# A transformer kernel on eight cores: the attention normalisation in halves of the tokens, the start rearranged, and a new instruction order

### What is the reference?

```python
def _L0_attn_ref(hidden_states, Wq, bq, Wk, bk, Wv, bv, Wo, bo, ln_w, ln_b):
    mu = jnp.mean(hidden_states, axis=-1, keepdims=True)
    var = jnp.mean(jnp.square(hidden_states - mu), axis=-1, keepdims=True)
    x = (hidden_states - mu) * jax.lax.rsqrt(var + EPS_LN) * ln_w + ln_b
    q = _l2norm((x @ Wq + bq).reshape(B, S, NH, HD))
    k = _l2norm((x @ Wk + bk).reshape(B, S, NH, HD))
    v = (x @ Wv + bv).reshape(B, S, NH, HD)
    state = q
    for _ in range(2):
        sim = jnp.einsum('bqhd,bkhd->bqhk', state, k)
        att = jax.nn.softmax(sim, axis=-1)
        state = jnp.einsum('bqhk,bkhd->bqhd', att, v)
    return hidden_states + state.reshape(B, S, H) @ Wo + bo

x = L0_attn_hidden_states                                   # (16, 512, 128)
x = x + 0.5 * _L0_ffn_ref(_layernorm(x), ...)               # x W^T + b + (x V) C^T
x = x + _L0_attn_ref(_layernorm(x), ...)                    # 16 heads of 8
x = x + 0.5 * _L0_ffn_ref(_layernorm(x), ...)
x = x + 0.5 * _L1_ffn_ref(_layernorm(x), ...)               # 8 experts, top 2, and a shared one
x = x + _L1_attn_ref(_layernorm(x), ...)                    # block mask
x = x + 0.5 * _L1_ffn_ref(_layernorm(x), ...)
```

### What does the change do?

The first attention's statistics, aggregation and inverse roots are made for two token chunks at a time, so that the first half starts after the first half of the feed-forward sum is added (a new semaphore, `ffn_half`), and the evictions of `p0_qkv` wait for the half that they need. The zeroing of later buffers on POOL, before one step at the head of its order, is split in two and placed behind `ffn_bias` and `p0_res`. The bias fold `refold` 2 on TensorE is placed behind the first `ffn_y`. The load of the low-rank weights (`loads[1]`) moves from the SP queue to the ACT queue. The planner's free time of TensorE starts at 850 ns instead of 400, `LONELY` is 717 instead of 463, among ready steps of an engine it now takes the longest tail of those that can start within `PATIENCE` ns of the earliest, and all values of `HURRY` are new, so that the order changes throughout.

```diff
--- before.py
+++ after.py
@@ -49,10 +49,11 @@
 DRAINED, WEIGHTS = 100, 107
 SCORE, AGAIN = 320, 335
 WARM = 222
-PE_START, QUIET = 400, 15000
+PE_START, QUIET = 850, 15000
 WATCHED, ENOUGH = 3400, 0.42
-LONELY = 463
+LONELY = 717
 BIAS = {"full": 100, "row": 100, "col": 100}
+PATIENCE = {"pe": 2, "act": 62, "dve": 36, "pool": 659, "sp": 447}
 
 WORK = {"st": 54, "sm": 54, "pv": 854, "ffn_y": 854, "o_y": 854, "m_logits": 60, "m_gu": 854, "m_up": 854, "m_down": 1920,
         "p0_qkv": 640, "p1_qkv": 640, "m_gt": 40, "m_bc": 400, "fold": 500, "refold": 500, "spread": 300, "warm": 213}
@@ -64,7 +65,8 @@
     "refold": (("pe", 640), ("act", 500)),
     "spread": (("pe", 500), ("act", 700)),
     "prep": (("act", 450),),
-    "zero": (("pool", 3700),),
+    "zero 0": (("pool", 1650),),
+    "zero 1": (("pool", 2200),),
     "masks": (("pool", 6600),),
     "load": (("sp", 1600),),
     "weights 0": (("sp", 500),),
@@ -78,8 +80,8 @@
     "ffn_bias": (("pool", 1270),),
     "ffn_y": (("pe", 890), ("dve", 525)),
     "ffn_rest": (("dve", 520),),
-    "p0_stats": (("dve", 850),),
-    "p0_aggr": (("dve", 300), ("pool", 2150)),
+    "p0_stats": (("dve", 440),),
+    "p0_aggr": (("dve", 160), ("pool", 1480)),
     "p0_xt": (("pe", 436), ("act", 480)),
     "p0_res": (("pool", 4600),),
     "p0_qkv": (("pe", 645), ("dve", 655)),
@@ -129,98 +131,101 @@
 }
 
 HURRY = {
-    ('di', 0, 0): -30200, ('di', 0, 1): 2100, ('di', 0, 2): 6400, ('di', 1, 0): -13800, ('di', 1, 1): -200,
-    ('di', 1, 2): 18800, ('di', 1, 3): 1200, ('divide', 0, 1): 14300, ('divide', 0, 2): -37700,
...
+    ('di', 0, 0): 43200, ('di', 0, 1): -100, ('di', 0, 2): -3900, ('di', 0, 3): 42400, ('di', 1, 0): -600,
+    ('di', 1, 1): 15200, ('di', 1, 2): -10000, ('di', 1, 3): -300, ('divide', 0, 3): 20200,
...
 }
 
 
@@ -236,7 +241,7 @@
 
 def parts_of(key):
 
-    return PARTS[f"{key[0]} {key[1]}" if key[0] in ("uts", "weights") else key[0]]
+    return PARTS[f"{key[0]} {key[1]}" if key[0] in ("uts", "weights", "zero") else key[0]]
 
 
 class Plan:
@@ -341,6 +346,7 @@
         while todo:
             best = None
             rows_from = []
+            choices = {engine: [] for engine in ready}
             for node in ready["pe"]:
                 if MODE.get(node[0][0]) == "row" and not node[1] and queues_next(queues, taken, node):
                     c = node[0][0]
@@ -374,9 +380,12 @@
                             for t in rows_from[1:4]:
                                 if start < t <= start + LONELY and t <= dry:
                                     start = t
-                    rank = (start - hurry, -tail[node])
-                    if best is None or rank < best[0]:
-                        best = rank, node, engine, start
+                    choices[engine].append((start - hurry, -tail[node], node, start))
+                if choices[engine]:
+                    soon = min(c[0] for c in choices[engine]) + PATIENCE[engine]
+                    first, late, node, start = min((c for c in choices[engine] if c[0] <= soon), key=lambda c: (c[1], c[0]))
+                    if best is None or (first, late) < best[0]:
+                        best = (first, late), node, engine, start
             assert best, "the steps wait for each other"
             _, node, engine, start = best
             key, i = node
@@ -486,12 +495,13 @@
     t.step("prep", after=[("weights", 2)])
     t.step("refold", 1, after=[("fold", 0)])
     t.step("spread", 0, after=[("weights", 3)])
-    t.step("refold", 2, after=[("weights", 2)])
+    t.step("refold", 2, after=[("weights", 2), (("ffn_y", 0, 0), "pe")])
     t.step("refold", 3, after=[("refold", 2), ("prep",), ("fold", 0)])
     t.step("spread", 1, after=[("weights", 4), ("p0_hi", 0, 1)])
     for i in range(4, 10):
         t.step("refold", i, after=[("weights", 4), ("p0_hi", 0, 1), ("refold", i - 1)])
-    zero = t.step("zero")
+    t.step("zero", 0, after=[("ffn_bias", 0, 0)])
+    zero = t.step("zero", 1, after=[("zero", 0), ("p0_res", 1)])
     masks = t.step("masks", after=[("weights", 4), ("p0_hi", 0, 1)])
 
 
@@ -510,13 +520,14 @@
 
         x = ("ffn_rest", b, 0)
         before = [("p0_op", b - 1, NG - 1, 1)] if b else []
-        t.step("p0_stats", b, after=[x])
-        t.step("p0_aggr", b, after=[("p0_stats", b)])
+        for half in range(2):
+            t.step("p0_stats", b, half, after=[x if half else (("ffn_y", b, 0), "dve")])
+            t.step("p0_aggr", b, half, after=[("p0_stats", b, half), ("p0_aggr", b, 0) if half else None])
         t.step("p0_xt", b, after=[x])
-        t.step("p0_res", b, after=[(("p0_xt", b), "pe"), ("p0_aggr", b)])
+        t.step("p0_res", b, after=[(("p0_xt", b), "pe"), ("p0_aggr", b, 1)])
         for tc in range(TC):
             t.step("p0_qkv", b, tc, after=[("p0_xt", b), ("refold", 3)] + before + [(("p0_qkv", b, tc - 1), "pe")] * (tc > 0),
-                   part_after=[("dve", ("p0_aggr", b))])
+                   part_after=[("dve", ("p0_aggr", b, tc // 2))])
             t.step("p0_squares", b, tc, after=[("p0_qkv", b, tc), ("p0_squares", b, tc - 1) if tc else None])
         for half in range(2):
             t.step("p0_sums", b, half, after=[("p0_squares", b, 2 * half + 1), ("p0_sums", b, 0) if half else ("p0_qkv", b, TC - 1)])
@@ -606,7 +617,7 @@
                                                       (turned, "pe") if turned else None] + sums[-1:]))
         copied.append(t.step("uts", *own, after=[sums[-1], state] + copied[-1:]))
         if kind == "S1":
-            t.step("divide", b, g, after=[("uts",) + own, zero])
+            t.step("divide", b, g, after=[("uts",) + own, ("zero", 0)])
             state = t.step("state", b, g, after=[("divide", b, g)])
         else:
             t.step("turn", *own, after=[("uts",) + own])
@@ -720,7 +731,7 @@
                                "st_ready exp_done pv_done ut_copied sm_ready sm_read "
                                "state_turned state_done o_added "
                                "ffn_var ffn_r ffn_biased ffn_done "
-                               "p0_var m_var p0_r p0_res p0_squared p0_first p0_lo_first p0_first_dup p0_hi p0_lo p0_dup "
+                               "ffn_half p0_var m_var p0_r p0_res p0_squared p0_first p0_lo_first p0_first_dup p0_hi p0_lo p0_dup "
                                "p1_var p1_r p1_res p1_hi p1_lo p1_dup v_moved "
                                "zeroed_first zeroed_rest masked prep m_r m_shifted m_exped m_indexed m_gated m_ranked summed gates_out m_xe m_tanh")
         o_part = [[ctx.enter_context(nc.semaphore(f"o{a}_part{b}")) for b in range(NB)] for a in range(2)]
@@ -824,7 +835,7 @@
             def weights(n, i):
 
 
-                for dst, source in loads[i] if i in (1, 3, 4) else ():
+                for dst, source in loads[i] if i in (3, 4) else ():
                     sp.dma_start(dst, source).then_inc(loaded[i], 16)
 
             def load(n, b):
@@ -1141,7 +1152,7 @@
 
         @block.scalar
         def _(act):
-            for i in (0, 2):
+            for i in (0, 1, 2):
                 for dst, source in loads[i]:
                     act.dma_start(dst, source).then_inc(loaded[i], 16)
 
@@ -1358,17 +1369,17 @@
 
             summed = {}
 
-            def sums(b, stats):
-
-                for tc in range(TC):
+            def sums(b, stats, chunks=range(TC)):
+
+                for tc in chunks:
                     ins = nc.vector.bn_stats(stats[:, tc, :], tok(b)[:, tc, :])
                 ins.then_inc(sem["summed"], 1)
                 summed["all"] = summed[id(stats)] = summed.get("all", 0) + 1
 
-            def aggregate(mv, stats):
+            def aggregate(mv, stats, chunks=range(TC)):
 
                 dve.wait_ge(sem["summed"], summed[id(stats)])
-                for tc in range(TC):
+                for tc in chunks:
                     ins = nc.vector.bn_aggr(mv[:, tc, :], stats[:, tc, :])
                 return ins
 
@@ -1387,7 +1398,7 @@
                 dve.wait_ge(sem["ffn_r"], n + 1)
                 dve.wait_ge(sem["ffn_biased"], n + 1)
                 dve.wait_ge(*filled(key))
-                add_ffn(b, k, 0, 2)
+                add_ffn(b, k, 0, 2).then_inc(sem["ffn_half"], 1)
 
             def add_ffn(b, k, first, end):
 
@@ -1405,14 +1416,14 @@
                 dve.wait_ge(*read(key))
                 dve.sem_inc(sem["ffn_done"], 1)
 
-            def p0_stats(n, b):
-
-                dve.wait_ge(sem["ffn_done"], no[("ffn_y", b, 0)] + 1)
-                sums(b, p0_st)
-
-            def p0_aggr(n, b):
-
-                aggregate(p0_mv, p0_st).then_inc(sem["p0_var"], 1)
+            def p0_stats(n, b, half):
+
+                dve.wait_ge(sem["ffn_done" if half else "ffn_half"], no[("ffn_y", b, 0)] + 1)
+                sums(b, p0_st, range(2 * half, 2 * half + 2))
+
+            def p0_aggr(n, b, half):
+
+                aggregate(p0_mv, p0_st, range(2 * half, 2 * half + 2)).then_inc(sem["p0_var"], 1)
 
```

(75 more changed lines are left out.)

### What does the profiler show before the change?

The page is one execution under the profiler, slowest core; times in us unless marked ns, Lnnn a source line. Parts: engine busy times, 40 slices in busy tenths (PEclk is TensorE's granted clock), DMA queues, the critical chain, the costliest instruction groups (busy, mean ns, idle before and its releaser), DMA issues.

```text
span 412.3 us, 7090 instructions; the slowest of 8 cores (409.8 to 412.3 us)
## 1 busy us (share of the span) xinstructions
PE 398.6 (97%) x2544; PEld 203.9 (49%) x2544; DVE 312.1 (76%) x723; ACT 280.4 (68%) x558; POOL 104.1 (25%) x137
## 2 busy tenths in 40 slices
PE   8889999999999999999999999999999999999996
PEld 7674334434343443338553553385545534348546
DVE  3481899898788876897948999849898999354571
ACT  2349999899999989443498755307988777952220
POOL 8556520000000133330400234404000322224440
PEclk9999999999999999999999999999999999999999
DMA  6400000000000000500010004000100040000500
GB/s 134 159 1 2 1 2 0 2 1 2 2 0 2 0 2 2 154 0 2 5 25 1 2 2 154 0 2 9 22 2 1 2 150 6 2 0 3 178 0 27
DMA packets 9587, 10.91 MB, mean 26 GB/s; under 512 B 5529, under 2 KB 8249, under 8 KB 9426
## 3 DMA queue, kind: packets, MB, share of 16 engines
q1 hardware_dynamic: 9266, 10.14, 8.5%
q10 hardware_dynamic: 288, 0.33, 0.4%
HBM read 9.30 MB, written 0.57 MB: 24 GB/s over the span
## 4 chain that ended last, share of the span: by engine, by line
PE 69%; DVE 16%; DMA 5%; POOL 3%; ACT 3%; issue 2%; DVEq 0%; ACTq 0%; POOLq 0%
PE ps L1042 17%; PE ps L1114 12%; PE ps L1024 10%; PE ps L893 9%; PE ps L1133 7%; PE ps L1062 7%; DVE shift L1540 5%; DMA G<-gates_dram 4%; PE ps L887 3%; PE ps L900 2%; ACT probs L1239 1%; POOL xe L1790 1%; DVE qk L1421 1%; DMA gates_dram<-gT 1%; PE ps L950 1%
## 5 line engine op out<-in xcount | busy, mean ns | idle before, releaser
L1239 ACT ACTIVATE probs<-ps 128x512 f32<-128x512 f32 x384 | 203.8, 629 | 47.2 <-PE ps L1024 46.0
L1540 DVE TENSOR_REDUCE shift<-ps 128x1 f32<-128x512 f32 x256 | 161.6, 681 | 17.8 <-PE ps L1062 15.1
L1042 PE MATMUL ps<-probs,v 128*32 128x512 f32 x768 | 101.2, 604 | 1.2 <-ACT probs L1239 0.7
L1024 PE MATMUL ps<-qT,kT 32*128 32x512 f32 x384 | 92.6, 490 | 0.0
L1062 PE MATMUL ps<-kT,qT 32*128 32x512 f32 x256 | 73.7, 490 | 0.1
L1114 PE MATMUL ps<-xe,w_sb 128*128 128x512 f32 x144 | 68.4, 607 | 2.0 <-POOL xe L1790 1.8
L1024 PEld LDWEIGHTS ps<-qT,kT 32*128 32x128 f32 x384 | 38.3, 181 | 55.6 <-ACT probs L1239 30.7
L1790 POOL TENSOR_TENSOR xe<-xT_m,G 128x512 f32<-128x512 f32 x36 | 45.7, 1272 | 66.2 <-PE ps L1114 40.3
L1062 PEld LDWEIGHTS ps<-kT,qT 32*128 32x128 f32 x256 | 29.6, 181 | 39.2 <-issue 13.8
L1314 ACT ACTIVATE hid<-ps 128x512 f32<-128x512 f32 x36 | 21.7, 602 | 32.1 <-PE ps L1114 32.1
L1114 PEld LDWEIGHTS ps<-xe,w_sb 128*128 128x128 f32 x144 | 24.5, 189 | 32.6 <-issue 18.1
(11 more groups left out here) (173 smaller groups left out, 385.6 us busy)
## 6 DMA issues: line engine op xcount, KB each, us to landing
G<-gates_dram SPq DMA_DIRECT2D x8, 768.0 KB, 6.7
w_sb<-in_w SPq DMA_DIRECT2D x1, 1152.0 KB, 8.6
w_sb<-in_w SPq DMA_DIRECT2D x1, 576.0 KB, 9.7
v<-v_tok SPq DMA_DIRECT2D x32, 18.0 KB, 1.9
X<-in_x SPq DMA_DIRECT2D x2, 256.0 KB, 4.5
out<-X SPq DMA_DIRECT2D x2, 256.0 KB, 4.4
wqkv<-in_wqkv ACTq DMA_DIRECT2D x1, 192.0 KB, 5.0
wqkv<-in_wqkv SPq DMA_DIRECT2D x1, 192.0 KB, 4.4
```

What stands on the lines that cost most here:

```text
L1024: nc.tensor.matmul(bank, kT[b][rows, g * S + kc * P:g * S + (kc + 1) * P], qT[b][rows, g * S:(g + 1) * S], start=True, stop=True).then_inc ...
L1042: ins = nc.tensor.matmul(bank[ROWS * j:ROWS * (j + 1), :], v[:, at:at + ROWS], probs[:, n % QUADS, j, :], start=(kc == 0), stop=(kc == TC ...
L1239: nc.scalar.activation(probs[:, quad % QUADS, lane[key], :], side_bank(key), ACT.Exp).then_inc(sem["exp_done"], 1)
L1540: nc.vector.tensor_reduce(negative[:, tc, at:at + 1], side_bank(key), AX_X, ALU.max, negate=True).then_inc(sem["sm_read"], 1)
```

### How fast was the old version?

| What | Value |
|---|---|
| time, median of 3 runs | 414.3 us (414.02 to 414.31) |
| profiled execution, its own time | 414.11 us |
| its span, slowest core (core 5) | 412.3 us; all cores 409.8 to 412.3 us |
| PE busy | 398.6 us (97%) |
| DVE busy | 312.1 us (76%) |
| ACT busy | 280.4 us (68%) |
| POOL busy | 104.1 us (25%) |
| granted TensorE clock, all cores | 1.0 |

### Did it help?

Change in run time: +1.5%.

The changed kernel takes 420.58 us (median, 417.49 to 421.99) against 414.3 us before: ratio 1.0148, 95% interval 1.0113 to 1.0183, so slower by about 6 us. The forecast was 410.8 us, with a range up to 415.3. In some executions of these kernels, of the kernel before too, several cores of a die drop together to a clock of 0.82 to 0.97 and the time reaches 432 to 462 us; the ratios, and what is said of single cores, leave those executions out.

What follows compares the result with a forecast made beforehand. Behind the head TensorE was taken as nearly always busy (59.51 of 60 us), ScalarE 57.22. Head savings of 0.8, 1.7 and about 1 us, together 3.5, with a neutral order, took 414.3 to 410.8 us, range 406.5 to 415.3.

Steps and rivals of the forecast that it cites:

- The head, said to gain 3.5 us: Work up to the first scores: three savings, all on the serial chain, together 3.5 us.
- Fewer dummies at the start: Start of TensorE: 450 ns more in the planner's start drops about two of sixteen dummies, estimated at 0.8 us.
- The bias fold behind the feed-forward product: TensorE's head: two matmul groups of 0.91 us leave the chain ahead of the feed-forward addition, about 1.7 us saved.
- Statistics and roots in halves: First attention: first roots overlap VectorE's second half, so the first eviction comes about 1 us sooner.
- the right wait, the projection on TensorE: First projected chunk: eviction then waits for transpose and projection instead of all roots, which come about 1 us sooner.
- The new order, taken as neutral: Behind the head: the new order feeds TensorE and ScalarE as tightly as the old, counted as no change.
- The head's gain was to move the end by as much: Behind the head: work is not made less, so the 3.5 us earlier start moves the end by about as much.
- The way named for the other side: Long stretch: TensorE or ScalarE idles 5 us or more in sum, ending near 416 us; slower overall given 0.2.

### Why was the prediction wrong?

**The main cause of the outcome.** The changed kernel took 420.6 us instead of 414.3 because its new order makes TensorE stand still for 0.85 us at about 42.4 us, in a stretch from which two weight folds and a bias spread have been moved away (they now run between 64 and 76 us). In the profiled execution the granted clock then falls on four of the eight cores: on the slowest it is 0.50 instead of 1.00, 1.2 instead of 2.4 GHz, from about 44.2 to 57.9 us, and in the mildest case for 3.4 us. Three to six cores lost clock in each of the six executions, and the slowest core sets the time. Filling the standstill with four dummy matmuls brought every core back to 0.999 or 1.000 and the time to 416.5 us. Moving the waiting pair of score matmuls one place later, with no work added, did the same: 416.1 us. These two are 1.6 and 1.7 us slower than the kernel before, timed in their own sessions, so about 4.6 of the 6.3 us go with the clock; the changed kernel was not timed again in those sessions. A standstill of 1.28 us built into the kernel before left the clock up in five of six executions and cost about 1.3 us by medians, so a standstill by itself is not enough. What in the new stretch makes the difference was not tried.

On the two levels: the Trainium skill, page "TensorE: Matmul & The Clock Gate", section "What's actually happening", says that a gate sets the rate by how busy TensorE has been recently, and that the throttled state is the default. The traces agree: half the rate comes behind a standstill, and the clock stays up where the standstill is filled or shortened. On what it costs, the Trainium skill's section "HAM oscillation — how this bites in real kernels" of that page tells of matmuls that run slow behind a gap; here a projection went from 0.91 to 1.65 us. The gaps told of there are waits for a DMA, longer than the matmuls between them; here 0.85 us was followed by the fall, and 1.28 us in another order, in five of six executions, by none.

**The head, said to gain 3.5 us: two terms right, one wrong.** The head is the work up to the first probabilities, the exponentials of the first scores. Fewer dummies at the start, sized at 0.8 us, gave 0.66 (6.71 to 6.05). The bias fold behind the feed-forward product, sized at 1.7, gave 1.66, as the difference: the addition started 2.32 us earlier, dummies included. Statistics and roots in halves were sized at 1 us and gave nothing: with the standstill filled, the kernel took 416.5 us with halves and 416.2 with all four chunks at once in the same order, and from the addition to the first eviction of a projected chunk it is 4.92 us in both, as before the change. The prediction had the right wait, the projection on TensorE, but took it to come about 1 us ahead of the old roots, as it did in the old order. In the new one the projection starts 3.87 us behind the start of the addition instead of 2.73 (10.74 to 14.61, 13.06 to 15.79): dummies stand on TensorE ahead of the transposes, and the fold of the projection weights, which the same change places later, is ready only at 14.55 us. The first roots had been done at 14.48 us. Between the slowest cores the head gained 2.57 us, from 30.37 to 27.80 us for the first probabilities; core by core 2.4 us in the mean.

**The new order, taken as neutral: this is the step that failed.** The head's gain was to move the end by as much, since TensorE was busy 59.5 of 60 us behind it. The rows showed how tight the old order was; they said nothing of the new one, and the whole order was new. Its larger cost is the clock, as above. But with the clock held up by the dummies the kernel was still slower than before, ratio 1.0029 (1.0007 to 1.005). On cores at full clock, first probabilities to end takes 384.4 to 386.7 us in the changed kernel and in the two with the standstill filled or shortened, against 380.5 to 382.5 us before: about 4 us more, which is more than the head gained. On core 0 of the changed kernel these are 3.80 us: 2.77 us more idle time of TensorE and 1.03 us more busy time. The grouped listing of that core shows the largest rise in the score matmuls for the row maxima, 256 in both kernels; before, then after:

```profile
L1062 PE MATMUL ps<-kT,qT 32*128 32x512 f32 x256 | 73.7, 489 | 0.1
```

```profile
L1073 PE MATMUL ps<-kT,qT 32*128 32x512 f32 x256 | 76.4, 491 | 1.1 <-ACT qT L1256 0.9
```

One takes as long as ever, but they overlap less, and occupy 2.7 us more; the dummies behind the head occupy 1.2 us more, and other groups less. That is read from the traces; no run separates these shares, and none separates the order from the change's other parts, save the halves. The kernel with all of the change's steps and the old priorities took 443.3 us in yet another order, with the clock falling too, and does not decide it.

**The way named for the other side.** The prediction's strongest way to a slower kernel was idle time of 5 us or more in the long stretch from the new order, ending near 416 us. That named the new order, and is about where the kernel comes to with the clock up, though from smaller terms: a head gain of 2.4 instead of 3.5 us and a loss of 4 us, of which 2.8 us on core 0 is idle. It left the clock out: here a standstill of 0.85 us was paid for with about 4.6 us more.

### What carries over to other kernels?

When a change replaces the whole order of work, the order is the largest unknown of the sum: a gain at the head is worth what the new order passes on, and rows of the old order can't vouch for it. Look in the new order for new standstills of TensorE, compare the granted clock core by core, and try the smallest swap or a few dummies there. Before taking a duration off a chain, find the next-latest input of the instruction behind it, and when the new order will have it ready.

### What was unexpected of the hardware?

One 0.85 us standstill was followed by half clock for 13.7 us on three of eight cores, for 3.4 us on a fourth, and by no loss there on the other four, all running the same instructions. A standstill of 1.28 us in another order was followed by none on any core of its profiled execution; in one of its six executions one core stood at 0.996, as happens in that order without it.
